# Routed experts: an earlier token turn, gelu kept in PSUM, and the low halves of the weights formed on VectorE

### What is the reference?

```python
logits = jnp.einsum('bsh,eh->bse', x, Wr)
probs = jax.nn.softmax(logits, axis=-1)
top_v, top_i = jax.lax.top_k(probs, 2)
top_v = top_v / jnp.sum(top_v, axis=-1, keepdims=True)
for e in range(8):
    w_e = jnp.sum(jnp.where(top_i == e, top_v, 0.0), axis=-1)
    h = jnp.einsum('bsh,mh->bsm', x, W1[e]) + b1[e]        # 256 -> 1024
    h = jax.nn.gelu(h, approximate=False)
    y = jnp.einsum('bsm,hm->bsh', h, W2[e]) + b2[e]        # 1024 -> 256
    out = out + y * w_e[..., None]
```

### What was edited?

TensorE turns the next tile's tokens ahead of unit 1 instead of unit 2, and ScalarE and VectorE take them in their step of unit 1. Gelu is written back into its PSUM bank instead of an SBUF buffer of two halves, so VectorE reads it from PSUM twice and ScalarE no longer waits for a buffer to come free. All four quarters of w_lo of the tiles from the second on are formed on VectorE, one per unit; GpSimd keeps only the adds of the results (and quarters 2 and 3 of the first tile).

```diff
--- before.py
+++ after.py
@@ -223,7 +223,7 @@
         take = pieces(big, 0)
         xt = take(2 * SUBS, ROW).rearrange("p (s u) r -> p s u r", u=SUBS)
         yt = take(2 * SUBS, D).rearrange("p (s u) d -> p s u d", u=SUBS)
-        gelu, b2r = take(2, GROUP), take(2, D)
+        b2r = take(2, D)
 
         U_PS, GL_PS, LG_PS, RANK_PS, TOTAL_PS, U0_PS = (bank[6][:, a:b] for a, b in (
             (0, 2), (4, 8), (16, 32), (32, 48), (48, 56), (64, 80)))
@@ -493,30 +493,28 @@
                 act.wait_ge(tokens_ready, t + 1)
                 act.activation(xt_hi[:, slot, :, :], bank[6].rearrange("p (c n) -> p c n", c=DC), ACT.Copy).then_inc(tokens_hi_done, 1)
 
-            def routed_step(t, slot, n_in, last, first):
+            def routed_step(t, slot, n_in, last):
 
                 act.wait_ge(b_in[slot], 32 * n_in)
                 for u in range(UNITS):
                     act.wait_ge(moe_ready, t * UNITS + u + 1)
-                    if not first or u >= 2:
-                        act.wait_ge(moe_lo, t * UNITS + u - 1)
                     for h in range(2):
-                        act.activation(gelu[:, u % 2, h * TILE:(h + 1) * TILE], bank[u][:, h * TILE:(h + 1) * TILE], ACT.Gelu,
+                        act.activation(bank[u][:, h * TILE:(h + 1) * TILE], bank[u][:, h * TILE:(h + 1) * TILE], ACT.Gelu,
                                        bias=b1r[:, slot, 2 * u + h:2 * u + h + 1]).then_inc(moe_gelu, 1)
+                    if u == 1 and not last:
+                        tokens_hi(t + 1, 1 - slot)
                     if not last:
                         split_hi(W_MO + t + 1, 1 - slot, u)
-                        if u == 2:
-                            tokens_hi(t + 1, 1 - slot)
 
             tokens_hi(0, 0)
             for q in range(2, QUARTERS):
                 split_hi(W_MO, 0, q)
-            routed_step(0, 0, 1, False, True)
-            routed_step(1, 1, 1, False, False)
+            routed_step(0, 0, 1, False)
+            routed_step(1, 1, 1, False)
             with act.Fori(1, TILES // 2) as i:
                 for slot in range(2):
-                    routed_step(2 * i + slot, slot, i + 1, False, False)
-            routed_step(TILES - 1, 0, TILES // 2 + 1, True, False)
+                    routed_step(2 * i + slot, slot, i + 1, False)
+            routed_step(TILES - 1, 0, TILES // 2 + 1, True)
 
 
         @block.vector
@@ -873,19 +871,19 @@
                 for u in range(UNITS):
                     T = t * UNITS + u
                     dve.wait_ge(moe_gelu, 2 * T + 2)
-                    dve.tensor_copy(h_hi[:, u, :], gelu[:, u % 2, :]).then_inc(dve_step, 1)
+                    dve.tensor_copy(h_hi[:, u, :], bank[u][:, :]).then_inc(dve_step, 1)
                     dve.wait_ge(dve_step, base + u + 1)
-                    dve.tensor_tensor(h_lo[:, u, :], gelu[:, u % 2, :], h_hi[:, u, :].bitcast(F32), ALU.subtract).then_inc(moe_lo, 1)
+                    dve.tensor_tensor(h_lo[:, u, :], bank[u][:, :], h_hi[:, u, :].bitcast(F32), ALU.subtract).then_inc(moe_lo, 1)
+                    if u == 1 and m < 4:
+                        tokens_lo(t + 1, 1 - slot)
                     if u == 1 and m >= 1:
                         results(t - 1, 1 - slot, n_put - (1 - slot), m - 1)
-                    if u < 2 and m < 4:
+                    if m < 4:
                         split_lo(W_MO + t + 1, 1 - slot, u)
                     if u == 2:
                         if m >= 2:
                             dve.wait_ge(added[slot], 16 * SUBS * n_put)
                         dve.tensor_copy(meta[:, slot, :, :], xt[:, slot, :, D:ROW]).then_inc(meta_done, 1)
-                        if m < 4:
-                            tokens_lo(t + 1, 1 - slot)
 
             tokens_lo(0, 0)
             base = steps[0]
@@ -983,21 +981,10 @@
                         ap=meta[:, slot, u, 0:1].bitcast(U32), axis=0), in_=yt[:, slot, u, :], in_offset=None,
                         compute_op=ALU.add).then_inc(added[slot], 16)
 
-            split_set(W_MO + 1, 1)
             pool.wait_ge(x1_out, 32)
-            pool.wait_ge(moe_y_done, 1)
-            add_results(0, 0)
-            split_set(W_MO + 2, 0)
-            with pool.Fori(0, (TILES - 3) // 2) as i:
-                for slot in (1, 0):
-                    t = 2 * i + 2 - slot
-                    pool.wait_ge(added[1 - slot], 16 * SUBS * (i + 1))
-                    pool.wait_ge(moe_y_done, t + 1)
-                    split_lo(W_MO + t + 2, slot, 2)
-                    add_results(t, slot)
-                    split_lo(W_MO + t + 2, slot, 3)
-            for t in (TILES - 2, TILES - 1):
-                pool.wait_ge(added[1 - t % 2], 16 * SUBS * ((t + 1) // 2))
+            for t in range(TILES):
+                if t:
+                    pool.wait_ge(added[1 - t % 2], 16 * SUBS * ((t + 1) // 2))
                 pool.wait_ge(moe_y_done, t + 1)
                 add_results(t, t % 2)
 
@@ -1352,7 +1339,7 @@
             def moe_step(t, slot, n_in, m):
 
                 for u in range(UNITS):
-                    if u == 2 and m < 3:
+                    if u == 1 and m < 3:
                         turn(t + 1, 1 - slot, n_in + 1 + slot)
                     moe_up(t, slot, u)
                     if u >= 2:
```

### Where does the old version spend its time?

One profiled execution on the slowest core, in us unless ns is written; L12 is line 12 of the kernel. 1 busy time (PEld: TensorE's weight loads), 2 busy tenths in 40 slices (PEclk: granted clock), 3 DMA queues, 4 the chain that ended last, 5 costly groups with the idle time before them and its releaser, 6 DMA issues.

```text
span 1097.2 us, 16718 instructions
## 1 busy us (share of the span) xinstructions
PE 950.1 (87%) x5950; PEld 866.2 (79%) x5950; DVE 643.9 (59%) x1064; ACT 437.3 (40%) x695; POOL 368.9 (34%) x196
## 2 busy tenths in 40 slices
PE   0578999999999999999999999619889888988885
PEld 0467777788888888899998888619789888888885
DVE  2586533432232332246788888538887777777782
ACT  1352422322332232255545444126455444544551
POOL 1463200100010010033254455135555564556653
PEclk9977999999999999999999999759998888888997
DMA  7025891110040020044445452056666665566642
GB/s 229 29 77 145 234 287 38 48 49 0 1 161 22 0 77 1 0 153 139 146 158 163 162 168 81 22 159 209 187 174 182 198 182 165 166 193 197 177 136 28
DMA packets 56021, 135.64 MB, mean 124 GB/s; under 512 B 9491, under 2 KB 26515, under 8 KB 55988
## 3 DMA queue, kind: packets, MB, share of 16 engines
q1 hardware_dynamic: 42242, 105.69, 30.3%
q0 software_dynamic: 12800, 28.50, 10.8%
q10 hardware_dynamic: 946, 1.03, 0.3%
HBM read 105.40 MB, written 29.79 MB: 123 GB/s over the span
## 4 chain that ended last, share of the span: by engine, by line
PE 55%; DVE 27%; issue 8%; DMA 3%; ACT 3%; SPq 1%; POOL 1%; DVEq 1%; ACTq 0%; POOLq 0%
PE bank L1010 17%; PE bank L1012 16%; PE bank L1011 16%; DVE h_hi L876 7%; DVE w_lo L536 5%; DVE small L753 2%; DVE big L727 2%; DMA cvec<-in_cond_v 2%; DVE big L863 1%; PE bank L1075 1%; DVE h_lo L542 1%; DVE xt_lo L854 1%; ACT big L504 1%; DVE w_lo L553 1%; DVE h_lo L878 1%
## 5 line engine op out<-in xcount | busy, mean ns | idle before, releaser
L927 POOL TENSOR_TENSOR w_lo<-raw,w_hi 128x1024 fp32r<-128x1024 f32 x86 | 230.4, 2691 | 570.1 <-ACT w_hi L349 512.3
L542 DVE SCALAR_TENSOR_TENSOR h_lo<-bank,h_hi 128x512 fp32r<-128x512 f32 x192 | 131.5, 690 | 257.7 <-ACT h_hi L354 257.1
L354 ACT ACTIVATE h_hi<-bank 128x512 fp32r<-128x512 f32 x192 | 114.4, 597 | 339.2 <-PE bank L1012 278.0
L1010 PE MATMUL bank<-act_hi,w_hi 128*128 (+2 forms) x528 | 182.6, 346 | 38.2 <-DVE w_lo L553 38.0
L1010 PE MATMUL bank<-h_hi,w_hi 128*128 128x256 f32 (+1 forms) x528 | 186.2, 353 | 5.4 <-DVE h_lo L558 3.6
L349 ACT ACTIVATE w_hi<-raw 128x1024 fp32r<-128x1024 f32 x172 | 181.0, 1055 | 0.0
L1012 PE MATMUL bank<-act_hi,w_lo 128*128 (+2 forms) x528 | 180.7, 342 | 0.0
L1011 PE MATMUL bank<-act_lo,w_hi 128*128 (+2 forms) x528 | 180.3, 341 | 0.0
L1011 PE MATMUL bank<-h_lo,w_hi 128*128 128x256 f32 (+1 forms) x528 | 179.4, 340 | 0.0
L1012 PE MATMUL bank<-h_hi,w_lo 128*128 128x256 f32 (+1 forms) x528 | 179.3, 340 | 0.0
L1010 PE MATMUL bank<-xt_hi,w_hi 128*128 128x256 f32 x368 | 116.5, 317 | 39.6 <-DVE xt_lo L854 39.6
(11 more groups left out here) (178 smaller groups left out, 1586.2 us busy)
## 6 DMA issues: line engine op xcount, KB each, us to landing
raw<-in_w_moe SPq DMA_DIRECT2D x92, 512.0 KB, 5.0
raw<-in_w_ex SPq DMA_DIRECT2D x64, 512.0 KB, 4.3
routed_x<-pad_rows POOLq DMA_DIRECT2D x2, 8385.0 KB, 39.4
raw<-in_w_sh SPq DMA_DIRECT2D x12, 512.0 KB, 4.8
big<-routed_x SPq DMA_DIRECT2D x22, 258.0 KB, 3.5
big<-in_moe_b SPq DMA_DIRECT2D x23, 128.0 KB, 3.1
big<-in_xT SPq DMA_DIRECT2D x4, 512.0 KB, 14.3
raw<-in_w_l SPq DMA_DIRECT2D x4, 512.0 KB, 15.6
```

The lines of the kernel that those rows point to most:

```text
L354: act.activation(h_hi[:, u % RING, :], bank[u % RING][:, :], ACT.Relu).then_inc(hi, 1)
L542: dve.scalar_tensor_tensor(h_lo[:, u % RING, :], bank[u % RING][:, :], 0.0, h_hi[:, u % RING, :].bitcast(F32), ALU.max, ALU.subtract).then ...
L927: pool.tensor_tensor(w_lo[:, slot, c], raw[:, q, :], w_hi[:, slot, c].bitcast(F32), ALU.subtract)\
L1010: pe.matmul(out, a_hi, b_hi, start=start, stop=False, skip_group_check=True)
```

### What were the times without the change?

| what | value |
|---|---|
| measured time, median of 3 | 1083.09 us |
| span of the profiled execution | 1097.2 us |
| busy over the span: PE, DVE, ACT, POOL | 87%, 59%, 40%, 34% |
| stretch 738.10 to 1067.90 (the routed tiles, 329.80 us): PE, DVE, ACT, POOL busy | 290.74, 262.62, 168.42, 181.32 us |
| the same stretch: granted TensorE clock, DMA share | 0.90, 0.63 |
| stretch 752 to 767 (15 us): matmuls, granted clock | 127, 1.00 |
| ScalarE in the tiles, mean: gelu of 256 columns, split of a weight quarter, xt_hi | 0.472, 1.059, 0.596 us |
| load of a tile's tokens, issue to landing | 3.5 us (median) |

### What happened to the run time?

Run time went up by 6.3%.

The kernel takes 1153.38 us (median of 4 runs, 1151.41 to 1156.57) against 1083.45 us before: a ratio of 1.0635, 95% interval 1.0583 to 1.0688. The forecast was 1038 us, range 1018 to 1062.

What follows compares the result with a forecast made beforehand. VectorE was taken as the floor at 12.5 us a routed tile, just above TensorE's 11.8; half a microsecond for handing over made 13.0, so 22 x (15.03 - 13.0) = 45 us saved: 1038 us, range 1018 to 1062.

Steps and rivals of the forecast that it cites:

- The step that failed: Routed tiles: VectorE's 12.5 us a tile plus half a microsecond for handing over makes the period 13.0 us, from 15.03.
- The prediction's first step: Routed tiles: each first unit's wait for xt_lo, 1.8 us (39.6 in all), should go with the earlier turn.
- The risk: Token turn: comes a unit sooner, while VectorE's copy freeing the buffer comes a weight subtraction later; load takes 3.5 us.
- strongest other side: Routed tiles: full VectorE falls behind, turn waits about 3 us, clock drops, period 15.5 us, 1094 us; slower 0.04.
- The landing of 3.5 us: Token load into the token buffer: taken to need 3.5 us in the changed kernel.
- The floor of VectorE: Routed tiles: VectorE's casts, h_lo, w_lo, xt_lo, bias add and scalings sum to 12.5 us, above TensorE's 11.8.
- The stretched casts: VectorE casts beside GpSimd's subtractions: one took 2.61 us, mean 1.06; to go with those subtractions, 0.68 taken from PSUM.

### Why was the prediction wrong?

**The main cause.** The kernel is slower because of the earlier turn of the tokens. TensorE now asks for the next tile's tokens one unit sooner than the load can bring them, waits 88.8 us for them in the 22 tiles after the first (4.0 us a tile, where the kernel before waited 0.6 us in all), and runs at half clock (0.50 granted) for some microseconds behind the wait. With the turn alone put back behind the second unit, and gelu in PSUM and all weight subtractions on VectorE kept, the kernel took 1043.29 us instead of 1153.38, at 0.957 of the kernel before. With the turn alone moved in the kernel before, it took 1111.84 us, 1.023 of it.

**The step that failed: the period taken as VectorE's work plus half a microsecond, 12.5 + 0.5 = 13.0 us, with the turn's wait for its tokens put at nothing.** The prediction's first step held: xt_lo came early enough, and the wait for it went from 39.6 us to 2.0. But a wait at the head of a tile was taken as a cost that can be moved out of the way, when what bound the changed kernel was a loop over tiles. A token buffer is free when VectorE has copied its tile's row numbers in unit 2; then come the load, TensorE's turn of them, unit 1 and its gelu, and VectorE's steps of units 1 and 2 up to the next tile's copy. With the turn ahead of unit 1 all of these stand in one row. In one round of the loop read from the trace they took 5.57 us (load), 0.66 (turn), 2.75 (unit 1 and gelu), 6.95 (VectorE) and 0.82 (SyncE's issue of the next load), 16.75 us; the mean of 22 tiles was 17.53, where before a tile took 15.03. With the turn behind unit 1, unit 1 and VectorE's step of it lie outside the loop, and the period was 12.6 us.

**The risk was named and priced too low.** The prediction said that the turn comes a unit sooner, that the copy comes a weight subtraction later and that the load takes 3.5 us. Its strongest other side had VectorE, full, fall behind, the turn wait about 3 us and a period of 15.5 us, and slower got a chance of 0.04. The wait and the clock behind it came as that case says, though larger: 4.0 us, a period of 17.5 us. Its reason did not, as VectorE was busy only 11.4 us of the 17.5. The chance should have come from walking the loop once. An estimate from durations of the kernel before: load 3.5 us, the 16 matmuls of turn and unit 1 at 0.118 = 1.9, gelu 0.9, and on VectorE two casts at the 0.68 us taken for them, two h_lo, xt_lo, bias add, two scalings and two w_lo, 7.3, make 13.6 us before any handing over, above the 13.0 us forecast. The loop traced in the kernel after, with its load put back to 3.5 us, gives about 16.75 - 2.0 = 14.7 us. Both estimates are above the forecast and still under the 15.03 us of before; what lies above them goes with the longer landing and the lower clock (0.87 in the routed tiles), whose shares no run parted.

**The landing of 3.5 us did not carry over.** It became 6.0 us. In the kernel before the tokens were issued 3.5 us (median) behind raw quarters 0 and 1, and raw quarter 3 had to wait for GpSimd; now they follow 2.3 us behind 1 MB of raw loads and quarters 2 and 3 come right after them. With the tokens put ahead of the quarters they landed in 3.4 us, and with the copy of the row numbers moved forward they went out earlier and landed in 6.5 us, at no gain (1156.2 us against 1153.4). With the turn put back the landing was 5.8 us, and did no harm. So an instruction order on VectorE that looks 1.2 us shorter bought nothing.

**The floor of VectorE was near, and it was not the limit.** I summed 12.5 us a tile for VectorE and 11.8 for TensorE, and took 13.0 as the period. With the turn put back the kernel ran at 12.6 us, VectorE busy 256.65 / 22 = 11.7 and TensorE 269.14 / 22 = 12.2 us a tile, and took 1043.29 us, near the forecast of 1038. So the period forecast fits the kernel without the early turn, with VectorE's sum 0.8 us too high. In the changed kernel VectorE is busy 11.4 us of 17.5 and cannot be what sets it.

**The stretched casts went as forecast.** The mean cast of gelu to h_hi on VectorE fell from 1.057 us to 0.686 us, though it now reads PSUM; from SBUF an undisturbed one took 0.43 us. The Trainium skill, in "VectorE: DVE Perf Modes", section "What auto-detection actually checks", states that the two-port mode needs the single source and the destination in SBUF; the 0.43 us from SBUF and the 0.68 us from PSUM agree. In "SBUF — State Buffer", section "SBUF: two separate sides", it states that VectorE and GpSimd hold a shared port pair as an exclusive lock for a whole instruction; the cast of 2.61 us before the change, which ended 0.28 us after GpSimd's subtraction, agrees, and with those subtractions gone no such cast in the tiles of the kernel after took over 0.693 us.

**What stays open.** The early turn costs 22 us on the kernel before and 110 us beside the rest of the change. The slower landing (3.6 against 6.0 us) and the weight subtraction ahead of the copy both point that way, but the two runs that shortened one of them alone brought no time. With the copy ahead of the subtraction the kernel took 1156.2 us, with the bias loads moved behind the tokens (landing 4.1 us) 1151.9 us, each with another link of the load queue in its place on the chain of waits. Freeing the tokens early and loading them first brought 64 us (1089.47 us), with ScalarE then waiting for raw quarters. How the 88 us between the two costs divide is not settled. Gelu in PSUM and the weight subtractions on VectorE were tested only together, so how their 4% divides is open too.

### What carries over to other kernels?

Before a step is moved earlier to hide its wait, follow the buffer that it reads: from the instruction that frees it, through the load's issue and landing, the step, and all that runs until the next tile's buffer is released. If that sum is above the busiest engine's work per tile, it sets the period, and if it is above the period that the kernel has, the move makes it slower, however idle the engines look. Where one queue issues every load in order, each wait in it delays all loads behind it, so test a reordering for what it pushes back, and try the parts of a combined change apart: here two of three parts together were worth 4% and the third lost it and more.

### What did the hardware show that I had not expected?

- A token load of 258 KB landed in 3.4 us ahead of the 512 KB quarters, and in 3.5, 5.8, 6.0 and 6.5 us at 3.5, 2.6, 2.3 and 1.9 us behind the first of quarters 0 and 1 (medians by kernel). In the kernel after the DMA engines were full (share 1.09 to 1.13, 326 to 342 GB/s) from 908 to 912 us, while their mean over the routed tiles was 0.53.
- GpSimd's subtraction can stretch VectorE's two-input operations as well. With the turn moved alone, the timeline has

```profile
863.11 3.99 DVE L878 TENSOR_TENSOR h_lo<-big,h_hi 128x512 fp32r<-128x512 f32 x1
863.61 2.93 POOL L927 TENSOR_TENSOR w_lo<-raw,w_hi 128x1024 fp32r<-128x1024 f32 x1
```

  where an h_lo that met no such subtraction took 0.69 us. In that kernel h_lo from SBUF took 1.235 us on the mean and w_lo 1.733 us, where the kernel before had 0.723 and 1.218 us; reading gelu from PSUM and with GpSimd off this work, they took 0.691 and 1.218 us. VectorE was then busy 289.93 us in the routed tiles for the same instructions that took 262.62 before. Which operations meet GpSimd is a matter of when they run, so a change of order alone moved VectorE's work by 10%.
- TensorE's granted clock moved with its waits: 0.87 in the routed tiles of the kernel after, where it waited 4.0 us a tile for tokens, 0.90 before, and 0.99 with the turn put back, where its waits for tokens and xt_lo were 0.4 us a tile. For the same matmuls it was busy 296.12 us at 0.87 and 269.14 us at 0.99.
